# Layer 2's product once in eight chunks, as eight tiles of 64 rows by 32 columns

### Which function is being tuned?

```python
def _cin(x, Ws, bs):
    B, F, D = x.shape
    h = x
    for i, (W, b) in enumerate(zip(Ws, bs)):
        O = W.shape[0]                      # 128, 128, 1
        H = h.shape[1]                      # 32, 64, 64
        z = jnp.einsum('bhd,bmd,ohm->bod', h, x, W.reshape(O, H, F))
        z = jax.nn.relu(z + b[None, :, None])
        if i < n_layers - 1:
            half = O // 2
            h, direct = (z[:, :half, :], z[:, half:, :])
        else:
            direct = z
        directs.append(direct)
    return jnp.sum(jnp.concatenate(directs, axis=1), axis=-1)   # (2048, 129)
```

### Which lines change?

`layer2_u` runs once in eight chunks. h2 holds eight chunks, even ones in rows 0 to 63 and odd ones in rows 64 to 127, four blocks of 512 columns. Each chunk has a matmul of its own over 64 rows and 32 columns; the even chunks' results go to `uz`, the odd ones' to `z0`, which between two uses by layer 0 is free. TensorE waits until ScalarE has read `z0`, and layer 0 of the chunk after next waits until VectorE has multiplied the odd chunks. VectorE's two multiplications are in the same step, the x rows for them come as eight transfers in one step instead of four in each of two, and sum, `out2`, `reduce2` and the store of `z2s` come one step later. `direct` has three slots instead of four, and `prod16` shares its buffer with `xa`, so the load of pairs also waits for the last reader of `prod16`. The clearing of `w2s` is gone.

```diff
-        prod16 = sb("prod16", [P, C])
+        prod16 = xa
...
-        direct = sb("direct", [P, BUFS, C])
+        direct = sb("direct", [P, 3, C])
...
-        h2 = sb("h2", [P, 2, C])
+        h2 = sb("h2", [P, 4, C])
...
-        w2s = sb("w2s", [P, 2 * F])
+        w2s = sb("w2s", [P, F])
...
-            def load_xq(i, s):
-                for k in range(BUFS):
-                    sp.dma_start(v[Q * k:Q * k + Q, s, :], rows_of(BUFS * i + k, 0, F)).then_inc(s_xq, 16)
+            def load_xq(e):
+                for half in range(2):
+                    for j in range(4):
+                        sp.dma_start(v[Q * j:Q * j + Q, 2 * (e % 2) + half, :],
+                                     rows_of(8 * e + 2 * j + half, 0, F)).then_inc(s_xq, 16)
...
                 if k == 0 and (i + 1 < NS):
                     sp.wait_ge(s_p16, i + 1)
+                    sp.wait_ge(s_r16, i + 1)
                     load_pairs(i + 1)
...
-                if k == 3:
+                if c % 8 == 4:
                     if g >= 1:
                         sp.wait_ge(s_z2s, g)
-                    load_xq(i, s)
-                if k == 3 and s == 0 and (i >= 1):
+                    load_xq(c // 8)
+                if k == 0 and s == 1 and (g >= 1):
                     store_z2(g - 1)
...
             def layer0(c, k, i):
                 if c >= 1:
                     pe.wait_ge(s_r0, c)
+                if c % 8 == 2 and c >= 10:
+                    pe.wait_ge(s_v, 2 * (c // 8) - 1)
...
-            def layer2_u(i, g, s):
-                pe.wait_ge(s_h2, BUFS * i + BUFS)
-                if s == 0 and (g >= 1):
-                    pe.wait_ge(s_z2, g)
-                elif s >= 1:
-                    pe.wait_ge(s_v, i)
-                for j in range(2):
-                    mm = nc.tensor.matmul(uz[H * j:H * j + H, :], w2s[:, :], h2[:, j, :], start=True, stop=True)
+            def layer2_u(e):
+                pe.wait_ge(s_h2, 8 * e + 8)
+                pe.wait_ge(s_r0, min(8 * e + 10, NC))
+                if e % 2:
+                    pe.wait_ge(s_v, 2 * e)
+                elif e:
+                    pe.wait_ge(s_z2, e // 2)
+                for j in range(4):
+                    for half, bank in enumerate((uz, z0)):
+                        rows = slice(H * half, H * half + H)
+                        mm = nc.tensor.matmul(bank[Q * j:Q * j + Q, :], w2s[rows, :], h2[rows, j, :],
+                                              start=True, stop=True)
                 mm.then_inc(s_u, 1)
...
-                if k == 0 and later:
-                    layer2_u(i - 1, g if s else g - 1, (s - 1) % SLABS)
+                if c % 8 == 0 and c >= 8:
+                    layer2_u(c // 8 - 1)
...
-                if k == 1 and s == 0 and later:
+                if k == 2 and s == 0 and later:
                     layer2_sum(g - 1)
...
-                if c >= BUFS:
-                    act.wait_ge(s_sum, c - BUFS + 1)
-                nc.scalar.activation(direct[:, k, :], z0[:, :], RELU, bias=b0s[:, :]).then_inc(s_r0, 1)
+                if c >= 3:
+                    act.wait_ge(s_sum, c - 2)
+                nc.scalar.activation(direct[:, c % 3, :], z0[:, :], RELU, bias=b0s[:, :]).then_inc(s_r0, 1)
...
-            def layer2(i, s):
-                dve.wait_ge(s_u, i + 1)
-                dve.wait_ge(s_xq, 64 * i + 64)
-                nc.vector.tensor_tensor(v[:, s, :], uz[:, :], v[:, s, :], ALU.mult).then_inc(s_v, 1)
+            def layer2(e, half):
+                t = 2 * (e % 2) + half
+                bank = z0 if half else uz
+                dve.wait_ge(s_u, e + 1)
+                dve.wait_ge(s_xq, 16 * 8 * (e + 1))
+                nc.vector.tensor_tensor(v[:, t, :], bank[:, :], v[:, t, :], ALU.mult).then_inc(s_v, 1)
...
                 mult_dp("A", c, k)
+                if c % 8 == 1 and c >= 9:
+                    layer2(c // 8 - 1, 1)
...
                 mult("Q", c, k)
-                if k == 1 and later:
-                    layer2(i - 1, (s - 1) % SLABS)
+                if c % 8 == 1 and c >= 9:
+                    layer2(c // 8 - 1, 0)
```

More of the change, by code:

```diff
@@ L82, in cin_kernel @@
         sums = sb("sums", [P, B])
-        w0raw = h2[:, :, :].rearrange("p a n -> p (a n)")
+        w0raw = h2[:, 0:2, :].rearrange("p a n -> p (a n)")
         w1raw = prod0[:, :, :].rearrange("p t n -> p (t n)")
@@ L140, in cin_kernel @@
         s_l16 = sem("pairA_ready")
+        s_r16 = sem("prod16_read")
         s_b16 = sem("pairB_ready")
@@ L221, in load_hi, with spread_hb @@
                     sp.dma_start(xhi[Q * q:Q * q + Q, k % 2, :, :], windows(c, 4 * T0 + q)).then_inc(s_xhi[k % 2], 16)
-            def spread_hb(c, k):
+            def spread_hb(c):
                 sp.wait_ge(s_r0, c + 1)
                 for dst, src, rows in ((0, Q, Q), (Q, 0, H), (3 * Q, 0, Q)):
-                    sp.dma_start(hbs[dst:dst + rows, :], direct[H + src:H + src + rows, k, :]).then_inc(s_hbs, 16)
+                    sp.dma_start(hbs[dst:dst + rows, :], direct[H + src:H + src + rows, c % 3, :]).then_inc(s_hbs, 16)
             def load_pairs(g):
@@ L241, in store_z2 @@
                 for s in range(SLABS):
-                    sp.dma_start(z2rows[bass.ds(LOAD * g + BUFS * s, BUFS), :],
-                                 z2s[Q * s:Q * s + BUFS, :]).then_inc(s_z2d, 16)
+                    first = LOAD * g + 8 * (s // 2) + s % 2
+                    sp.dma_start(z2rows[first:first + 7:2, :], z2s[Q * s:Q * s + 4, :]).then_inc(s_z2d, 16)
             def step(g, s, k):
@@ L253, in step @@
                     sp.wait_ge(s_p16, i + 1)
+                    sp.wait_ge(s_r16, i + 1)
                     load_pairs(i + 1)
                 if 1 <= c < NC - 1:
-                    spread_hb(c + 1, (k + 1) % BUFS)
+                    spread_hb(c + 1)
                 if c + 3 < NC:
@@ L314, in _ @@
             for s in range(SLABS):
-                sp.dma_start(z2c[last + BUFS * s:last + BUFS * s + BUFS, :],
-                             z2s[Q * s:Q * s + BUFS, :]).then_inc(s_z2c, 16)
+                first = last + 8 * (s // 2) + s % 2
+                sp.dma_start(z2c[first:first + 7:2, :], z2s[Q * s:Q * s + 4, :]).then_inc(s_z2c, 16)
             sp.wait_ge(s_otc, 5)
@@ L323, in _ @@
         def _(pool):
-            nc.gpsimd.memset(w2s[:], 0.0).then_inc(s_cst, 1)
             nc.gpsimd.memset(ident[:], 0.0).then_inc(s_cst0, 1)
@@ L330, in _ @@
             for q in range(4):
-                pool.wait_ge(s_cst, q + 2)
+                pool.wait_ge(s_cst, q + 1)
                 nc.gpsimd.memset(qsel[Q * q:Q * q + Q, q:q + 1], 1.0).then_inc(s_cst, 1)
@@ L337, in product16 @@
                     pool.wait_ge(s_b16, g)
+                    pool.wait_ge(s_r16, g)
                 nc.gpsimd.tensor_tensor(prod16[:, :], xa[:, :], xb[:, :], ALU.mult).then_inc(s_p16, 1)
@@ L366, in step @@
                     pool.wait_ge(s_l16, i + 2)
-            pool.wait_ge(s_cst, 6)
+            pool.wait_ge(s_cst, 5)
             product16(0)
@@ L386, in _ @@
         def _(pe):
-            pe.wait_ge(s_cst, 6)
+            pe.wait_ge(s_cst, 5)
             pe.wait_ge(s_wrot, 1)
@@ L494, in _ @@
             chunks(step)
-            layer2_u(NS - 1, NG - 1, SLABS - 1)
+            layer2_u(NC // 8 - 1)
             layer2_sum(NG - 1)
@@ L533, in copy_ha @@
                 for half in range(2):
-                    last = nc.scalar.copy(h1[0][H * half:H * half + H, :], direct[H:O, k, :])
+                    last = nc.scalar.copy(h1[0][H * half:H * half + H, :], direct[H:O, c % 3, :])
                 last.then_inc(s_ha, 1)
@@ L546, in copy_hb @@
                         row = H + Q * ((q + 1) % 2)
-                        last = nc.scalar.copy(h1[1][Q * q:Q * q + Q, :], direct[row:row + Q, c, :])
+                        last = nc.scalar.copy(h1[1][Q * q:Q * q + Q, :], direct[row:row + Q, c % 3, :])
                     last.then_inc(s_hb, 1)
@@ L561, in second16, with out1 @@
                 if q < 2:
-                    nc.scalar.copy(pairB[Q * q:Q * q + Q, :], prod16[3 * Q:P, :])
+                    last = nc.scalar.copy(pairB[Q * q:Q * q + Q, :], prod16[3 * Q:P, :])
+                    if q == 1:
+                        last.then_inc(s_r16, 1)
                 else:
                     nc.scalar.copy(pairB[3 * Q:P, :], pairA[3 * Q:P, :].bitcast(F32)).then_inc(s_b16, 1)
-            def out1(c, k, g):
+            def out1(c):
                 act.wait_ge(s_used["S"], c + 1)
[L568 to L572, removed]
+                if c >= 8:
+                    act.wait_ge(s_u, c // 8)
+                row = H * (c % 2)
+                nc.scalar.activation(h2[row:row + H, c % 8 // 2, :], z1[0:H, :], RELU, bias=b1s[0:H, :]).then_inc(s_h2, 1)
+                nc.scalar.activation(direct[H:O, c % 3, :], z1[H:O, :], RELU, bias=b1s[H:O, :]).then_inc(s_z1r, 1)
             def out2(g):
@@ L592, in step @@
                 cast("R", c)
```

(20 more changed lines are left out.)

### What did one profiled run look like?

How to read it: one execution, slowest core, us unless ns; L and a number is a source line. 1 busy time by engine, 2 the same in 40 slices (tenths; PEclk the granted TensorE clock), 3 DMA queues, 4 the chain that set the end, 5 groups by cost and what they waited for, 6 DMA issues and landing times.

```text
span 1973.2 us, 23773 instructions
## 1 busy us (share of the span) xinstructions
PE 1933.9 (98%) x7512; PEld 1381.4 (70%) x7512; DVE 1857.7 (94%) x1340; ACT 1615.2 (82%) x1811; POOL 1851.7 (94%) x584
## 2 busy tenths in 40 slices
PE   5899999999999999999999999999999999999997
PEld 2577777677777777777767777777776777777775
DVE  6799999999999999999999999999999999999996
ACT  4688888888888888888888888888888888888885
POOL 1799999999999999999999999999999999999996
PEclk8899999999999999999999999999999999999999
DMA  8889888888888898888888988889888988888862
GB/s 191 194 199 204 196 200 188 205 198 199 202 190 197 202 204 196 189 200 198 202 198 193 202 197 201 193 198 204 200 193 199 201 195 198 196 192 205 198 158 56
DMA packets 287869, 381.30 MB, mean 193 GB/s; under 512 B 109504, under 2 KB 109504, under 8 KB 287488
## 3 DMA queue, kind: packets, MB, share of 16 engines
q1 hardware_dynamic: 286832, 378.20, 84.6%
q10 hardware_dynamic: 912, 1.59, 0.3%
HBM read 345.53 MB, written 17.84 MB: 184 GB/s over the span
## 4 chain that ended last, share of the span: by engine, by line
PE 89%; POOL 3%; SPq 3%; DMA 1%; ACT 1%; issue 1%; DVE 1%; ACTq 0%; DVEq 0%; POOLq 0%
PE z L442 65%; PE z L415 21%; POOL prodl L348 3%; PE uz L453 1%; PE z L423 1%; SPq L233 1%; DMA hbs<-direct 1%; ACT prodh L516 0%; SPq L217 0%; SPq L226 0%; PE uz L459 0%; SPq L213 0%; DMA x_chunks<-in_r_x_dram 0%; SPq L221 0%; POOL pairA L343 0%
## 5 line engine op out<-in xcount | busy, mean ns | idle before, releaser
L348 POOL TENSOR_TENSOR prodl<-prod,prodh 128x2048 fp32r<-128x2048 f32 x508 | 1768.2, 3516 | 56.3 <-ACT prodh L516 52.0
L516 ACT CAST prodh<-prod 128x2048 fp32r<-128x2048 f32 x508 | 752.8, 1482 | 128.6 <-DVE prod L697 123.7
L442 PE MATMUL z<-prodh,w1Th 128*128 128x512 f32 x2032 | 798.9, 393 | 9.8 <-ACT direct L572 7.3
L442 PE MATMUL z<-prodl,w1Th 128*128 128x512 f32 x2032 | 793.1, 390 | 0.0
L442 PE MATMUL z<-prodh,w1Tl 128*128 128x512 f32 x2032 | 792.7, 390 | 0.0
L442 PEld LDWEIGHTS z<-prodh,w1Th 128*128 128x128 f32 x2032 | 382.7, 188 | 151.2 <-issue 41.8
L415 PE MATMUL z<-prod,w0T 128*128 128x512 f32 x1024 | 460.1, 592 | 0.7 <-ACT xlo L636 0.7
L442 PEld LDWEIGHTS z<-prodh,w1Tl 128*128 128x128 f32 x2032 | 382.5, 188 | 81.2
L442 PEld LDWEIGHTS z<-prodl,w1Th 128*128 128x128 f32 x2032 | 382.4, 188 | 78.0
L715 DVE TENSOR_TENSOR prodl<-dp,prodh 128x1024 fp32r<-128x1024 f32 x254 | 309.8, 1220 | 65.7 <-ACT prodh L521 65.7
L415 PEld LDWEIGHTS z<-prod,w0T 128*128 128x128 f32 x1024 | 193.6, 189 | 195.8 <-issue 185.0
(11 more groups left out here) (75 smaller groups left out, 784.8 us busy)
## 6 DMA issues: line engine op xcount, KB each, us to landing
xlo<-x_chunks SPq DMA_DIRECT2D x512, 256.0 KB, 7.2
xhi<-x_chunks SPq DMA_DIRECT2D x512, 256.0 KB, 4.5
x<-x_chunks SPq DMA_DIRECT2D x512, 64.0 KB, 2.0
hbs<-direct SPq DMA_DIRECT2D x252, 64.0 KB, 2.4
hbs<-direct SPq DMA_DIRECT2D x126, 128.0 KB, 2.5
x_chunks<-in_r_x_dram SPq DMA_DIRECT2D x132, 64.0 KB, 7.7
xa<-x_chunks SPq DMA_DIRECT2D x128, 64.0 KB, 4.8
xb<-x_chunks SPq DMA_DIRECT2D x128, 64.0 KB, 4.7
```

Source lines behind the costliest of these rows:

```text
L348: nc.gpsimd.tensor_tensor(prodl[:, tiles(n), :], prod1[:, tiles(n), :], prodh[:, tiles(n), :].bitcast(F32), ALU.subtract).then_inc(s_lo[n], 1)
L442: mm = nc.tensor.matmul(z1[:, :], w, p, start=first and t == FIRST[n] and m == 0, stop=last and t == FIRST[n] + COUNT[n] - 1 and m == len( ...
L516: nc.scalar.copy(prodh[:, tiles(n), :], prod1[:, tiles(n), :]).then_inc(s_hi[n], 1)
```

### What were the times without the change?

| | before |
|---|---|
| time, median of three runs | 1976.0 us |
| profiled execution | 1974.96 us, span 1973.2 us |
| granted TensorE clock, mean | 0.993 |
| PE busy | 1933.9 us (98%) |
| VectorE (DVE) busy | 1857.7 us (94%) |
| GpSimd (POOL) busy | 1851.7 us (94%) |
| ScalarE (ACT) busy | 1615.2 us (82%) |
| DMA queue 1, share of 16 engines | 84.6% |
| chain that ended last | PE 89%, POOL 3%, SPq 3% |

### Did it help?

The kernel needs nearly the same time, 0.27% less.

The changed kernel takes 1970.64 us (median of ten runs, 1969.86 to 1972.57), the kernel before 1976.1 us on the same chip: a ratio of 0.9973, 95% interval 0.9964 to 0.9983. It is 5.5 us faster; 15 were forecast.

A forecast was written before the change was run, and what follows sets the result against it. The prediction took TensorE to bound the steady part. From 1976 us it took 19 us for cheaper layer-2 products and added back 4 us for the other engines: 1961 us, range 1954 to 1973.

The forecast's parts named there:

- TensorE set the pace before: Steady part of the kernel before: TensorE bounds it, its matmuls following at 0.23 us, idle for hardly 10 us before them.
- a product cost 1.2 us: TensorE, kernel before: one layer-2 product delays the next matmul by 1.20 us; streaming time, not the number of tiles, sets this.
- 19 were forecast: TensorE's layer-2 products: 16 new ones at about 1.2 us each, so 19 us go.
- the matmuls on the two halves of the rows run beside each other: New layer-2 product on TensorE: taken as likelier, about 1.2 us each, 19 us go; following each other, 7 us go.
- the allowance for the other engines: GpSimd, 94% busy, may not follow the whole gain, and SyncE's transfer queue grows: 4 us taken off the gain.
- The 94% over the whole span: GpSimd's busy share in the kernel before, given as reason that the others may not follow the whole gain.
- eight more x loads in one step would hold back SyncE's `hbs` transfers: SyncE's queue: hb spread 5 us or more late, TensorE stalls 2.5 us in 16 rounds, 1997 us; slower: chance 0.09.

### Why was the prediction wrong?

- That TensorE set the pace before, and that a product cost 1.2 us, held: in the kernel before, TensorE's step (from one layer 0 to the next) took 15.79 us with a product and 14.55 without. With all of the change in and only GpSimd's two instructions on the pairs (the product of `xa` and `xb`, and the rest of `pairA`) shortened from 512 to 64 columns, the kernel took 1955.28 us. The kernel before with the same shortening took 1974.15 us, so the change is worth 18.9 us where GpSimd does not hold it back; 19 were forecast.
- That the matmuls on the two halves of the rows run beside each other held too: the new product's sixteen instructions on eight tiles cost 1.21 us, and a step with them took 15.8 us. The Trainium skill's page TensorE: Matmul & The Clock Gate (Part 3: Packing small matmuls — row/col tiling) gives a pack the span of one matmul and about 4 ns for each further tile. The trace agrees in kind: eight starts within 0.04 us, some 6 ns apart.
- The step that failed is the allowance for the other engines, "I take off 4 us" for GpSimd and SyncE, a figure without a sum behind it. The loss is 14.7 us, almost four times as large, and it stands in the loop through GpSimd. That is the main cause of the outcome. In eight chunks the change leaves four with no layer-2 work on TensorE, 58.2 us. The loop (layer 0 on TensorE, then rounding and products on ScalarE and VectorE for 9.4 us, then GpSimd's work of 44.4 us, then TensorE's next layer 0) needs 59.2 us for them, so 0.98 us are lost in each of 15 rounds. Shortening GpSimd's pair work by 2 us in four chunks made the changed kernel 15.4 us faster. GpSimd's work alone, 58.1 us, would not pass TensorE's 58.2: the waits for ScalarE in the loop, 0.87 us, carry it over. Whether a shorter way through ScalarE and VectorE would do as well is untried.
- The sum, as the runs have it: two products of 1.24 us give way to one of 1.26, so 16 x (2 x 1.24 - 1.26) = 19.5 us of TensorE's time, less 14.7 us, leave 4.8 us, against 5.5 measured. The kernel before also lost about 2 us by itself to GpSimd's pair work (its shortening was worth 2.1 us there). If all of that went too, 6.8 us would be gained; how much of it went, and what else moved by a microsecond, is not shown. In the profiled executions layer 0 of the fifth chunk starts at 93.71 us in the changed kernel and at 91.87 us in the one before, ahead of any layer-2 product, and no run shows why.
- The loss could have been read from the kernel before, from GpSimd's group on its page and from POOL's timeline (the lines below). There, `prodl` took 3516 ns on average, sixteen in four chunks, some 0.05 us less each by their starts. With the pair work of 2.7 us and a wait for ScalarE of 0.69 us at the group's first chunk that makes close to 59 us, against 58.2 us of TensorE's without a product. The 94% over the whole span hid this: from 942.80 to 1002.90 us GpSimd is busy for 58.77 of 60.10 us, but in the first 95 us it idles for more than half of the time.

```profile
L348 POOL TENSOR_TENSOR prodl<-prod,prodh 128x2048 fp32r<-128x2048 f32 x508 | 1768.2, 3516 | 56.3 <-ACT prodh L516 52.0
...
942.03 13.91 POOL L348 TENSOR_TENSOR prodl<-prod,prodh 128x2048 fp32r<-128x2048 f32 x4 [0.69 <-ACT prodh L516]
955.87 1.32 POOL L338 TENSOR_TENSOR prod<-xa,xb 128x512 f32<-128x512 f32 x1
...
971.50 1.30 POOL L343 TENSOR_TENSOR pairA<-prod,pairA 64x512 fp32r<-64x512 f32 x1
```

- The prediction feared that eight more x loads in one step would hold back SyncE's `hbs` transfers, which spread half of `relu(z0)` over partitions. That cost nothing that shows: with the eight loads spread over two other steps, and the four stores of `z2s` left where they were, the kernel took 1970.5 us against 1970.64. ScalarE's waits for the `hbs` transfers even fell from 44.1 to 17.7 us, as its line in the waits of the changed kernel shows (total, times, longest):

```profile
ACT hb L554 <- DMA hbs<-direct: 17.7, 13, 10.9
```

- That the loss comes with four chunks in which TensorE has neither product nor sum, and not with a new wait of the change, is seen in the kernel before with every second product left out: 1964.46 us, 11.8 us gained where 16 x 1.24 = 20 us of TensorE's time went. Groups of four chunks that kept the sum gained 1.24 us each, groups with neither only 0.27 us. Still untried is a kernel that puts the sum into the four chunks without a product; what it would bring is open.

### What carries over to other kernels?

Before work is taken from the engine that sets the pace, add up the next engine's work and its loop waits over the period in which the work repeats (here four chunks), and compare that with what the first engine will have left there: the larger of the two sets the period's new time. Here the work gathered into fewer, cheaper pieces left every second period bare: those ran at the next limit, 59.2 us, and the full ones kept the old pace. To test it, shorten the suspected engine's side work in both kernels: here that was worth little before (2.1 us) and much after (15.4 us), and the limit had moved there.

### What was not expected of the hardware?

The cost of a layer-2 product or sum did not depend on the number of its tiles: four instructions on two tiles of 64 columns, eight on four tiles of 32, and sixteen on eight tiles of 64 rows by 32 columns each delayed the next matmul by 1.19 to 1.21 us. And SyncE issues its transfers at unlike rates: the pair loads of the kernel before start 0.63 us apart, the eight x loads of the changed kernel 0.46 us (3.67 us for all).
